# Causal attention operands: one doubled buffer of high and low parts, stacked by eight two-piece transfers an image

### Which function is being tuned?

```python
t = _to_tokens(x)                       # 16 images x 256 tokens x 96 channels
t = t + _L2_attn_ref(_ln_t(t), L2_attn_w_attn, L2_attn_w_proj)
t = t + _L2_ffn_ref(_ln_t(t), ...)
t = t + _L3_attn_ref(_ln_t(t), ...)
t = t + _L3_ffn_ref(_ln_t(t), ...)
...
def _L2_attn_ref(x, w_attn, w_proj):    # 6 heads of 16
    q, k, v = jnp.split(x @ w_attn, 3, axis=-1)
    ...
    att = jnp.einsum('bqhd,bkhd->bhqk', q, k) * scale
    att = jnp.where(causal[None, None], att, jnp.finfo(att.dtype).min)
    att = jax.nn.softmax(att, axis=-1)
    out = jnp.einsum('bhqk,bkhd->bqhd', att, v).reshape(b, t, c)
    return out @ w_proj
```

### What was edited?

`hi` and `lo` become one tensor `hl`, with an index `par` for the image and one for the part, so that two images have a buffer each. The semaphore of the transfers becomes two, `stacked0` and `stacked1`, and the split of an image waits for the transfers of the image two before it. The four products are stacked by one transfer per side each, eight in all, whose source is two pieces of a partition (256 queries and 256 keys, 1 KB each), high or low as the product wants; the last six wait for the low part as well. Before there were twelve: four of 96 KB and eight of 48 KB.

```diff
-STK = 16 * 12
+STK = 16 * 8
...
-        hi = sb("hi", [C, 2, N], F32R)
-        lo = sb("lo", [C, 2, N], F32R)
+        hl = sb("hl", [C, 2, 2, 2, N], F32R)
...
                 def stack(n, par):
-                    for part, moves in ((hi, ((0, 0, 2), (1, 0, 1), (2, 1, 2))), (lo, ((3, 0, 2), (2, 0, 1), (1, 1, 2)))):
-                        sp.wait_ge(*upto(l, "hi" if part is hi else "lo", n + 1))
-                        for t, a0, a1 in moves:
-                            for hh in range(2):
-                                r0 = hh * 4 * HD + t * HD
-                                sp.dma_start(qk[r0:r0 + HD, par, :, a0:a1, :].bitcast(F32),
-                                             part[hh * (C // 2):(hh + 1) * (C // 2), a0:a1, :].bitcast(F32)).then_inc(own(l, "stacked"), 16)
+                    sp.wait_ge(*upto(l, "hi", n + 1))
+                    for t, (hq, hk) in enumerate(((0, 0), (0, 1), (1, 0), (1, 1))):
+                        if t == 1:
+                            sp.wait_ge(*upto(l, "lo", n + 1))
+                        parts = hl[:, par, :, :, :].rearrange("c a h x -> c (a h) x")[:, hq:hk + 3:hk + 2 - hq, :]
+                        for hh in range(2):
+                            r0 = hh * 4 * HD + t * HD
+                            sp.dma_start(qk[r0:r0 + HD, par, :, :, :].bitcast(F32),
+                                         parts[hh * (C // 2):(hh + 1) * (C // 2)].bitcast(F32)).then_inc(own(l, f"stacked{par}"), 16)
...
-            def queries(l, n, par):
+            def queries(l, n, par, m=0):
...
-                    if not isinstance(n, int) or n > 0 or l == 3:
-                        act.wait_ge(*upto(l, "stacked", n * STK))
-                    nc.scalar.activation(hi[:, :, :], ps[0:C, 7, :].rearrange("p (a t) -> p a t", a=2), ACT.Copy).then_inc(own(l, "hi"), 1)
+                    if not isinstance(n, int) or l == 3:
+                        act.wait_ge(*upto(l, f"stacked{par}", m * STK))
+                    nc.scalar.activation(hl[:, par, :, 0, :], ps[0:C, 7, :].rearrange("p (a t) -> p a t", a=2), ACT.Copy).then_inc(own(l, "hi"), 1)
...
-                    pe.wait_ge(*upto(l, "stacked", (n + 1) * STK))
+                    pe.wait_ge(*upto(l, f"stacked{par}", (m + 1) * STK))
...
-                    V.tensor_tensor(lo[:, :, :], ps[0:C, 7, :].rearrange("p (a t) -> p a t", a=2), hi[:, :, :].bitcast(F32), ALU.subtract).then_inc(own(l, "lo"), 1)
+                    V.tensor_tensor(hl[:, par, :, 1, :], ps[0:C, 7, :].rearrange("p (a t) -> p a t", a=2), hl[:, par, :, 0, :].bitcast(F32), ALU.subtract).then_inc(own(l, "lo"), 1)
```

More of the change, by code:

```diff
@@ L65 @@
 TURN = {"ln2": 0, "lnf2": 8, "ln3": 16, "lnf3": 24}
-LOOP_ADDS = {"xb": B + 2, "q_ps": B + 2, "hi": B + 2, "lo": B + 2, "stacked": STK * (B + 2), "v_ps": B + 1, "v_sb": B + 1,
+LOOP_ADDS = {"xb": B + 2, "q_ps": B + 2, "hi": B + 2, "lo": B + 2, "stacked0": STK * (B // 2 + 1), "stacked1": STK * (B // 2 + 1), "v_ps": B + 1, "v_sb": B + 1,
              "s_ps": 3 * B + 2, "max": 3 * B + 2, "exp": 6 * B + 2, "tr": 6 * B, "et0": 3 * B, "et1": 3 * B,
@@ L249, in _ @@
                         stack(it * 2 + (par + 2), par)
-                sp.wait_ge(*upto(l, "stacked", STK * (B + 2)))
+                for par in range(2):
+                    sp.wait_ge(*upto(l, f"stacked{par}", STK * (B // 2 + 1)))
             def load_gates(t):
@@ L468, in _ @@
                         if l > 1 and u == 0:
-                            queries(l, i + 2, par)
+                            queries(l, i + 2, par, it + 1)
                         if l == 1 or u == 1:
@@ L520, in _ @@
             act.wait_ge(sg("xn_copied"), TURN["lnf3"] + 8)
-            act.wait_ge(*upto(3, "stacked", STK * (B + 2)))
+            for par in range(2):
+                act.wait_ge(*upto(3, f"stacked{par}", STK * (B // 2 + 1)))
             split_high(0)
@@ L690, in weigh_values, with keys_ready @@
                 return last
-            def keys_ready(l, n):
+            def keys_ready(l, n, m, par):
                 if l == 1:
@@ L717, in _ @@
                 project_qk(l, 1, 1)
-                keys_ready(l, 0)
+                keys_ready(l, 0, 0, 0)
                 score_unit(l, 0, 0, 0, 0)
@@ L726, in _ @@
                         if u == 1:
-                            keys_ready(l, i + 1)
+                            keys_ready(l, i + 1, it + par, npar)
                         score_unit(l, par if u == 0 else npar, (u + 2) % 3, j % 2, k + 2)
@@ L1030, in maxima, with keys @@
                 last.then_inc(own(l, "max"), 1)
-            def keys(l, n):
+            def keys(l, n, par, m=0):
                 if l > 1:
                     dve.wait_ge(*upto(l, "hi", n + 1))
-                    if not isinstance(n, int) or n > 0 or l == 3:
-                        dve.wait_ge(*upto(l, "stacked", n * STK))
-                    V.tensor_tensor(lo[:, :, :], ps[0:C, 7, :].rearrange("p (a t) -> p a t", a=2), hi[:, :, :].bitcast(F32), ALU.subtract).then_inc(own(l, "lo"), 1)
+                    if not isinstance(n, int) or l == 3:
+                        dve.wait_ge(*upto(l, f"stacked{par}", m * STK))
+                    V.tensor_tensor(hl[:, par, :, 1, :], ps[0:C, 7, :].rearrange("p (a t) -> p a t", a=2), hl[:, par, :, 0, :].bitcast(F32), ALU.subtract).then_inc(own(l, "lo"), 1)
             def values(l, n, par):
@@ L1083, in _ @@
                     V.tensor_scalar(wa(f"l{l}_q"), wa(f"l{l}_q"), QS, None, ALU.mult).then_inc(sg(f"l{l}_wq"), 1)
-                keys(l, 0)
+                keys(l, 0, 0)
                 values(l, 0, 0)
@@ L1087, in _ @@
                 maxima(l, 1, 1)
-                keys(l, 1)
+                keys(l, 1, 1)
                 with dve.Fori(0, B // 2) as it:
@@ L1102, in _ @@
                             copy_probs(0)
-                            keys(l, i + 2)
+                            keys(l, i + 2, par, it + 1)
                             copy_probs(1)
```

### What does the profiler show before the change?

How to read it: one execution, slowest core, us unless ns; L and a number is a source line. 1 busy time by engine, 2 the same in 40 slices (tenths; PEclk the granted TensorE clock), 3 DMA queues, 4 the chain that set the end, 5 groups by cost and what they waited for, 6 DMA issues and landing times.

```text
span 991.9 us, 17861 instructions
## 1 busy us (share of the span) xinstructions
PE 805.8 (81%) x5418; PEld 609.9 (61%) x5418; DVE 637.2 (64%) x1620; ACT 571.7 (58%) x1313; POOL 172.5 (17%) x235
## 2 busy tenths in 40 slices
PE   0875899999996648889886686468888878999997
PEld 0851677777775625666664466245666657677775
DVE  6218577677776345666656599546665655687876
ACT  0220577777772136666765652346676755687885
POOL 7002333333330300000000000010000000034344
PEclk9996899999996577999998698769999996799999
DMA  5000000000002912222222000022222220213140
GB/s 177 1 0 1 1 0 0 0 0 0 0 0 20 108 30 76 82 79 84 78 81 64 1 0 1 13 84 76 83 78 80 84 75 1 67 41 80 40 79 18
DMA packets 57810, 44.21 MB, mean 45 GB/s; under 512 B 32048, under 2 KB 46000, under 8 KB 57648
## 3 DMA queue, kind: packets, MB, share of 16 engines
q1 hardware_dynamic: 57328, 42.22, 17.2%
q0 software_dynamic: 448, 1.57, 0.6%
HBM read 12.24 MB, written 3.21 MB: 16 GB/s over the span
## 4 chain that ended last, share of the span: by engine, by line
PE 45%; SPq 24%; DVE 15%; DMA 9%; ACT 3%; issue 3%; POOLq 0%; POOL 0%; DVEq 0%; ACTq 0%
SPq L242 23%; PE ps L625 9%; DMA qk<-lo 7%; PE ps L887 7%; PE ps L876 7%; PE ps L744 5%; PE ps L688 4%; ACT hi L436 2%; DVE chst L948 2%; DVE on L967 2%; DVE xn L942 2%; PE ps L559 1%; PE ps L580 1%; PE ps L863 1%; PE ps L589 1%
## 5 line engine op out<-in xcount | busy, mean ns | idle before, releaser
L422 ACT ACTIVATE ee<-ps,nmax 128x128 f32<-128x128 f32 (+1 forms) x588 | 209.4, 443 | 4.3 <-DVE nmax L1025 3.1
L744 PE MATMUL ps<-w,ee 128*128 128x128 f32 x960 | 141.7, 276 | 24.6 <-DVE big L1096 24.6
L744 PEld LDWEIGHTS ps<-w,ee 128*128 128x128 f32 x960 | 112.3, 143 | 46.4 <-ACT ee L422 31.3
L1028 DVE TENSOR_REDUCE nmax<-ps 128x2 f32<-128x256 f32 x200 | 101.8, 551 | 56.6 <-PE ps L636 56.6
L409 ACT ACTIVATE big<-ps 128x512 f32<-128x512 f32 (+1 forms) x192 | 99.4, 544 | 37.4 <-PE ps L744 37.3
L1289 DVE TENSOR_TENSOR hhl<-ee,hhl 128x512 fp32r<-128x512 f32 x96 | 80.3, 842 | 31.0 <-ACT hhl L533 29.5
L625 PE MATMUL ps<-kh,big 128*128 128x256 f32 x400 | 98.3, 390 | 1.1 <-ACT ee L422 1.1
L1025 DVE TENSOR_REDUCE nmax<-ps 128x4 f32<-128x1024 f32 x50 | 61.1, 1221 | 54.6 <-PE ps L625 54.6
L688 PE MATMUL ps<-big,vh 128*32 128x256 f32 (+1 forms) x1188 | 92.2, 353 | 0.0
L298 POOL TENSOR_TENSOR big<-qs,w 96x256 f32<-96x256 f32 x108 | 62.8, 614 | 135.2 <-ACT qs L431 135.2
L625 PEld LDWEIGHTS ps<-kh,big 128*128 128x128 f32 x400 | 74.9, 194 | 17.5 <-issue 6.2
(11 more groups left out here) (230 smaller groups left out, 1289.5 us busy)
## 6 DMA issues: line engine op xcount, KB each, us to landing
qk<-hi SPq DMA_DIRECT2D x72, 96.0 KB, 2.9
qk<-hi SPq DMA_DIRECT2D x144, 48.0 KB, 2.1
qk<-lo SPq DMA_DIRECT2D x72, 96.0 KB, 2.9
qk<-lo SPq DMA_DIRECT2D x144, 48.0 KB, 2.1
big<-moe_gate SPq DMA_DIRECT2D x8, 768.0 KB, 6.8
w<-w_in SPq DMA_DIRECT2D x1, 1735.5 KB, 13.3
xc<-x_in SPq DMA_DIRECT2D x4, 384.0 KB, 6.1
l_mix<-on SPq DMA_DIRECT2D x8, 192.0 KB, 6.8
```

Of the source, the lines that this page charges most:

```text
L422: last = nc.scalar.activation(ee[:, ke, hh, qc, 0:w], src, ACT.Exp, bias=nmax[:, kp, hh, qc:qc + 1])
L744: last = nc.tensor.transpose(ps[:, 4 + hh, b * P:(b + 1) * P], ee[:, u, hh, qc, tc * P:(tc + 1) * P], ident)
L1028: last = V.tensor_reduce(out=nmax[:, kp, :, qc], in_=ps[:, 2 * kp:2 * kp + 2, qc * N:qc * N + scores_cols(l, qc)], axis=AX.X, op=ALU.max, ...
```

### How long did it take before?

| | |
|---|---|
| measured, median of 3 | 998.22 us (996.81 to 1000.58) |
| the profiled execution | 993.85 us, span 991.9 us |
| TensorE busy | 805.8 us (81%) |
| VectorE busy | 637.2 us (64%) |
| ScalarE busy | 571.7 us (58%) |
| GpSimd busy | 172.5 us (17%) |
| critical chain, issues on SyncE's queue (line 242) | 23% of the span |
| critical chain, landing of the transfers from `lo` | 7% of the span |
| critical chain, TensorE | 45% of the span |

### What was expected?

The issue of transfers was taken to bound the causal stages, TensorE afterwards: 1.04 us over 32 images is 33 us, with the stage starts 36 us together, from 998.2 to 962 us, range 954 to 973.

### What happened to the run time?

The kernel now needs 4.3% less time.

| | before | after |
|---|---|---|
| median | 997.51 us (992.29 to 1000.58, 4 runs) | 953.80 us (953.31 to 956.55, 4 runs) |
| ratio, 95% interval | | 0.957 (0.953 to 0.962) |
| the profiled execution's span | 991.9 us | 951.9 us |

The account below looks back on a forecast made before the run.

Parts of the forecast that it names:

- the direction and the mechanism: Causal stages: faster (chance 0.93), because transfers leave the path and TensorE takes over the pace from their issue.
- both parts: Causal stages: four fewer issues (2.5 us an image), and one image's high part written while the other's transfers still run.
- the bottleneck was the issue and not the moving of bytes: Causal stages: issue of transfers sets the pace, 9.69 us an image; four issues go, bytes stay the same.
- The cost of a two-piece issue: SyncE's queue in the causal stages: eight issues at 0.63 us each, 5.1 us an image.
- a doubling as the way to lose: Two-piece issues cost 1.2 us, eight take 9.6; queue sets about 9.75 us an image, 1004 us; slower overall 0.03.
- The slack of 1 us: Projection to scores: transfers need 8.6 us, scores come some 10 us after, so transfers leave the path.
- TensorE's pace after the change: Causal stages: TensorE takes over at 8.46 us plus small gaps, say 8.65 us an image.
- the forecast 1.04 us each: Causal stages: gain an image, 9.69 - 8.65 us; over 32 images 33 us.
- the 3 us that the forecast gave the two starts: Before each stage's first scores: four issues fall away, 2.5 us twice, some lost to low clock; raises 33 to 36 us.

### Why the direction and the mechanism were right and the gain was too small

**The main cause.** Before the change both causal stages ran at the pace of a serial loop through a single buffer: 9.69 us an image, made of the 0.60 us in which the high part is written (the split), twelve issues 0.635 us apart and 2.09 us until the last had landed. Only then did the next split start. The change takes this loop off the path, and TensorE sets the pace almost alone, at 8.46 us. From the first split to the last the two stages took 333.9 us before and 291.0 us after, 42.9 us less. The spans of the same two profiled executions differ by 40.0 us, the medians by 43.7 us.

**The two halves are not added; either does nearly all of it.** With the second buffer alone, twelve transfers kept, the kernel took 957.6 us; with the eight transfers alone, one buffer kept, 958.3 us; with both 953.8 us. Each half brings the loop down to about what TensorE needs: by overlap (8.59 us an image, with TensorE still waiting 0.33 us for the transfers) or by a shorter train (0.6 + 4.5 + 3.1 us, about 8.3, hidden behind 8.46). With one buffer, eight transfers and TensorE's causal-mask products left out this serial loop came out at 8.28 us an image. The forecast credited both parts without saying that one would do.

**That the bottleneck was the issue and not the moving of bytes** held. The forecast held that issuing the transfers, not moving them, set the pace. The bytes of an image did not change, and the transfers kept the 16 DMA engines busy 28% of the time before and 33 to 37% after, while the time fell. The Trainium skill's page "Perfetto Trace Analysis", section "What "DMA-bound" means", names a sequencer whose track is solid with transfers as a bound of its own, and puts that window down to making descriptors, not to moving data. The trace agrees for the trains, twelve issues of 0.59 us with 0.04 between them; between trains SyncE waited about 2 us an image for the landing and the split, so the bound was the loop and not the sequencer alone.

**The cost of a two-piece issue** was forecast as unchanged at 0.63 us from one to the next, with a doubling as the way to lose (1004 us). An issue took 0.599 us against 0.592, and in the steady state they follow each other every 0.64 us.

**The slack of 1 us was forecast, in part by luck.** The forecast put 8.6 us from the end of the projection to the last landing, and 10 us to the scores that need it. It came to 8.3 and 9.4 us: projection's end at 441.01, last issue at about 446.15, landed near 449.3, scores at 450.38. In the 8.6 eight spacings of issues were counted (5.1 us) where seven lie between the first and the last (4.5), and the landing was put at 2.9 us and took 3.1 to 3.2. In the 10 us stood 1.45 us from a projection to the next first scores, of which 0.46 was the wait for the old loop; 0.92 is left. The errors cancel to 1.1 us.

**The step that was mis-sized** is TensorE's pace after the change: "8.46 us plus small gaps, say 8.65". The splits stand 8.39 and 8.53 us apart in turn, 8.46 on average, and TensorE is busy 28.80 of 29 us. Both waits of the old steady state, 0.46 us for the stacked rows and 0.77 us for the copy on VectorE, came from the same loop; the first went, and of the second 0.07 us is left in TensorE's chain. The 26 rounds of the steady state won 31.8 us, where the forecast 1.04 us each would be 27.0: 4.8 us more. The first images were put too low as well. In the first four intervals between splits the stages won 5.6 and 5.5 us, 11.1 together. Two of these eight intervals lie ahead of the loops over the images; six rounds at 1.04 us and the 3 us that the forecast gave the two starts make 9.2: 1.9 us more.

**What it left out** is 2.9 us given back outside the two stages. With it the account of the profiled executions closes: 36.2 us forecast, 4.8 and 1.9 more in the stages, 2.9 less outside, 40.0 us. In the 100 us that follow the first causal stage, TensorE's granted clock was 0.78 before and 0.75 after with nearly the same work (62.1 and 63.4 us busy). Whether that is the whole of the 1.6 us lost there was not tested.

**TensorE is the bound now, but a second path runs level with it.** Leaving out the causal-mask products, 0.97 us an image of TensorE's work, in the changed kernel gave 941.9 us, at 7.97 us an image and not 7.5. The path from the projection over the split, the low part and the copy to the transposes takes 2.13 us of a round in the changed kernel and 2.12 us without the mask products. In the changed kernel TensorE's work beside it ends 0.07 us earlier, so work taken from TensorE there brings nothing.

### What carries over to other kernels?

Where one issuing queue, one landing and one small producer form a loop through a single buffer, add up the loop and set it beside the busiest engine's time for a round: overlap and a shorter train are two remedies for the same loop, and the gain ends where the next bound stands, so they do not add. Take the waits that follow from the loop (here a copy queued behind a late split) out together with it, and expect the engine that takes over to close its gaps. When the new bound is found, look for a second path beside it before pricing the next change: here one of 2.1 us on ScalarE and VectorE was as long as the part of TensorE's round that it runs beside, and of 0.97 us of work taken out 0.49 us an image was gained.

### What did the hardware show beside this?

- A transfer whose source has two pieces of 1 KB a partition was issued in 0.599 us, one of a single piece of 1 or 2 KB in 0.592 us. The same 96 KB landed in 3.1 us as two pieces and 2.9 us as one, and 48 KB in 2.1 us; whether the 0.2 us come from the pieces or from eight transfers of 96 KB in a row, where there were four of 96 and eight of 48, is not shown. The Trainium skill's page "DMA: Bandwidth & Descriptors", section "Anatomy of one DMA — SWDGE (gpsimd) path", gives a fixed cost of about 2.0 us, most of it the confirmation of the last write, and bytes at 436 GB/s above it. For 96 KB that would be about 2.2 us, by an estimate from the page's figures for transfers issued by GpSimd. These transfers, inside SBUF and issued from SyncE, took 3.1 us, and from 48 to 96 KB the landing grew by 0.8 us, so for them the measured times are the ones to use.
- With one buffer and eight transfers TensorE still ran at 0.62 of its full speed between 384 and 388 us and at 0.53, near the 1.2 GHz level, between 388 and 392 us of the first causal stage, where the changed kernel had the full 2.4 GHz from 384 us on. Between 376 and 384 us TensorE had been busy 6.01 us of 8 in the one and 7.05 in the other. The steady pace of both is 8.46 us there, and the first images make 6.4 us of the 6.8 us by which the two stages are longer with one buffer. The medians of the two kernels are 4.5 us apart, and the fastest run with one buffer, 954.2 us, lies within the runs of the changed kernel.
- A wait that the profile puts down to one engine can be that of another. Ahead of the second three transposes of an image it names ScalarE's exponentials both before the change (0.97 us) and after it (0.27 us), while in both kernels the transposes went on 0.15 us after the end of a copy on VectorE.
